# Causal attention: ScalarE lays the exponents' mask into the banks that it has read, and the matmuls add to it

## The chip, the cores and the metric

One core of one Trainium2 chip runs the whole program. The metric is the device time of one execution in microseconds (us); 1857.29 us is the median of three runs of the kernel before (1857.21 to 1857.7).

## The reference

The reference is a decoder of twelve sublayers on `x` of 8 batches x 128 tokens x 256 features; each sublayer ends in a residual and a layer norm. The change touches one of them, the causal self-attention `L2_attn` with 16 heads of 16 features:

```
q, k, v = (h @ W.T + b).reshape(B, S, 16, 16)          # S = 128
scores  = einsum("bqhd,bkhd->bhqk", q, k) / sqrt(16)
scores  = where(tril(ones(S, S)), scores, most negative float)
attn    = softmax(scores, axis=-1)
out     = einsum("bhqk,bkhd->bqhd", attn, v) @ Wo.T + bo
```

## The kernel before, in words

The program runs the sublayers one after the other, each in blocks in which TensorE (PE), VectorE (DVE), ScalarE (ACT) and GpSimd (POOL) have instruction streams of their own, tied by semaphores. `attend` (L683) is the middle block of every plain attention sublayer. It is called with `causal=True` for `L2_attn` alone. There it works through U = 8 units, one for each batch; a unit holds all 16 heads, four in each of four groups of 32 partitions (r = 0 to 3).

PSUM has eight banks. Two (0 and 1) take the scores by query, from which DVE takes row maxima; four (2 to 5) take the exponents, that is the scores by key, transposed, minus their row maximum; bank 7 takes the product with the values. There is one set of each, so units take turns on them.

For unit u the steps are these.

- `score(u, r)` (L758, L762): two matmuls, and one of an identity with `after_row` that adds -1e30 where the key comes after the query. Three of the four calls for a unit wait for DVE; `score(u, 1)` instead waits for `limitsT_ready` of unit u - 1, since ACT must first have read the turned limits out of the same bank.
- `row_maximum` (L903) on DVE, one for each r, and then two small operations (L920, L921) that split the 16 maxima into two bfloat16 pieces.
- `turn_limits(u)` (L767): PE turns the pieces; ACT copies them to SBUF (`piecesT`, L862).
- `exponent(u)` (L777, L781): 16 matmuls of keys against queries into the four banks, then four matmuls of the identity with `before_row`, the mask. It waits until ACT has taken the exponentials of unit u - 1 out of the banks (`probs_ready`).
- `limit(u)` (L789): 16 small matmuls that add the negated maxima.
- ACT: two exponentials of 128 x 1024 each, two banks each, PSUM to SBUF (L871). Later it copies the products with the values (`heads_read`, L857).
- `read(u)` (L805), `turn_read(u)` (L815) on PE, `out(u)` on DVE.

The order on each engine is written out by hand. On PE, turn u of the loop is:

```
turn_limits(u); score(u + 1, 0); score(u + 1, 1); exponent(u); score(u + 1, 2)
limit(u); score(u + 1, 3); turn_read(u - 2); read(u - 1)
```

On ACT, turn u of the loop is:

```
copy piecesT(u); copy heads_read(u - 2); exponentials of u
```

ACT waits for `limitsT_psum(u)` ahead of the first, for `read_psum(u - 2)` ahead of the second and for `exponents_ready(u)` ahead of the third. Each engine runs its own list strictly in that order, so what stands behind a waiting instruction waits too. In the last turns, where there is no unit u + 1, the `score` calls fall away.

`before_row` (L396) is a bfloat16 constant of 128 x 512 in SBUF: 0 where the query is not before the key, -1e30 where it is, four times side by side.

Of the kernel before, what the change touches and what calls it, by code (L numbers as in the profile page):

```python
# [28 lines left out]
P = 128  # L29
# [251 lines left out]
def joined(parts):  # L281
# [16 lines left out]
    "decays_ready", "cb_psum", "mixed_ready", "y_part", "y_copied", "square_ready", "gated_ready", "squares_summed",  # L298
    "sums_ready", "sums_used", "wq_ready", "wT_psum", "wT_ready", "spread_ready",
    "masked_ready", "limits_ready", "limitsT_psum", "limitsT_ready", "exponents_ready", "values_spread",  # L300
    "read_psum", "read_copied", "read_turned",
)


# [378 lines left out]
def attend(p, QT, KT, V, O, heads, causal=False, parts=((0, P),), beside=None):  # L683
# [4 lines left out]
    nc, s, bank = p.nc, p.s, p.bank  # L688
# [4 lines left out]
    U = B * per_b  # L693
# [5 lines left out]
    with ExitStack() as ctx, nc.Block(no_gpsimd_drain=True) as block:  # L699
# [3 lines left out]
        Q1 = sb("Q1", [P, 2, DC, per_row, P])  # L703
# [11 lines left out]
        scores, exponents = bank[0:2], bank[2:6]  # L715
        score_bank = lambda r: scores[(r + 1) % 2]
        turned = scores[0].bitcast(BF16)[:, 0:P]
        group = lambda r: slice(32 * r, 32 * r + 32)

        @block.sync  # L720
        def _(sync):
            sync.dma_start(pick_bits[:, :], p.dram["pick"][:, (np_ - 1) * 4 * P:np_ * 4 * P]).then_inc(s.loaded.up(16), 16)
# [20 lines left out]
        def _(pe):  # L743
# [25 lines left out]
            def exponent(u):  # L769
                b, c0 = u // per_b, (u % per_b) * span  # L770
                pe.wait_ge(s.masked_ready.sem, s.masked_ready.at(b * DC + c0 + span - 1))
                if u:
                    pe.wait_ge(s.probs_ready.sem, s.probs_ready.at(2 * (u - 1) + 1))
                n = per_row * P
                for k in range(span):
                    for r in range(4):
                        nc.tensor.matmul(exponents[r][:, k * n:(k + 1) * n], KT[group(r), c0 + k, b * P:(b + 1) * P],  # L777
                                         Q1[group(r), b % 2, c0 + k, :, :].rearrange("p h q -> p (h q)"), start=(k == 0), stop=False)
                if causal:
                    for r in range(4):  # L780
                        nc.tensor.matmul(exponents[r][:, :], p.c16("ident"), p.c16("before_row"), start=False, stop=False)  # L781

            def limit(u):

                pe.wait_ge(s.limitsT_ready.sem, s.limitsT_ready.at(u))
                for slot in range(4):
                    cols = slice(slot * P, (slot + 1) * P)
                    for r in range(4):
                        ins = nc.tensor.matmul(exponents[r][:, cols], pick_rows[group(r), cols], piecesT[group(r), u % 2, :],  # L789
                                               start=False, stop=(slot == 3))  # L790
                ins.then_inc(s.exponents_ready.up(), 1)

            def read(u):
# [30 lines left out]
            for u in range(U + 2):  # L824
                more, here = u + 1 < U, u < U
                if here:
                    turn_limits(u)
                if more:
                    score(u + 1, 0)
                if u >= 2 and np_ == 2:  # L830
                    turn_read(u - 2)
                if more:
                    score(u + 1, 1)
                if here:
                    exponent(u)
                if more:
                    score(u + 1, 2)
                if here:
                    limit(u)
                if more:  # L840
                    score(u + 1, 3)
                if u >= 2 and np_ == 1:
                    turn_read(u - 2)
                if 1 <= u <= U:
                    read(u - 1)
                if u == U:
                    hold_clock(p, bank[2], 4)

        @block.scalar
        def _(act):  # L850
            nc.scalar.preload_act_table(ACT.Exp)
            def copy_read(u):
                for k in range(np_):
                    act.wait_ge(s.read_psum.sem, s.read_psum.at(np_ * u + k))
                    if u >= 2:
                        act.wait_ge(s.read_turned.sem, s.read_turned.at(u - 2))
                    nc.scalar.copy(heads_read[:, u % 2, k, :, :].rearrange("p h q -> p (h q)"), raw_bank(k)[:, :]).then_inc(s.read_copied.up(), 1)  # L857

            for u in range(U + 2):
                if u < U:  # L860
                    act.wait_ge(s.limitsT_psum.sem, s.limitsT_psum.at(u))
                    nc.scalar.copy(piecesT[:, u % 2, :], turned).then_inc(s.limitsT_ready.up(), 1)  # L862
                if u >= 2 and np_ == 1:
                    copy_read(u - 2)
                if u < U:
                    act.wait_ge(s.exponents_ready.sem, s.exponents_ready.at(u))
                    if u >= 2:

                        act.wait_ge(s.read_psum.sem, s.read_psum.at(np_ * (u - 2) + np_ - 1))
                    for k in range(2):  # L870
                        nc.scalar.activation(PT[:, u % 2, 2 * k:2 * k + 2, :, :].rearrange("p r h q -> p (r h q)"),  # L871
                                             p.psum[:, (2 + 2 * k) * 512:(4 + 2 * k) * 512], ACT.Exp).then_inc(s.probs_ready.up(), 1)
                if 1 <= u <= U and np_ == 2:
                    copy_read(u - 1)

# [2241 lines left out]
```

## Time and profile before

| what | value |
|---|---|
| median of the runs | 1857.29 us |
| span of the profiled execution, core 0 | 1858.0 us, mean granted clock 0.917 |
| busy in the span | PE 1552.8 us (84%), PEld 1122.7 (60%), DVE 1343.7 (72%), ACT 826.8 (44%), POOL 452.8 (24%) |
| instructions | 30112 |
| the causal block | some 60 us of the span, from 1137 us on |

The span is the profiled execution's own time from its first instruction to its last, and no other time of that execution is given; it lies 0.7 us above the median of the runs. PE is the matmuls, PEld the loading of their weights, which runs beside them. L and a number is a line of the kernel. The PE clock is given as the granted share of full speed: 1.00 is the upper of its two levels (2.4 GHz), 0.50 the lower (1.2 GHz). The page's chain of waits covers only the last microseconds of the program, far from the change, so the block is read from the timeline of its engines.

### The profile page before, as it was taken

How to read it: one execution, taken by the hardware profiler on the slowest of the kernel's cores; microseconds unless marked ns; L12 is line 12 of the kernel's file. 1: busy time of each engine (PE TensorE's matmuls, PEld its weight loads, DVE VectorE, ACT ScalarE, POOL GpSimd, SP SyncE). 2: the span in 40 equal slices, each digit the busy share in tenths (PEclk: the TensorE clock that was granted, in tenths of full speed). 3: DMA queues.
4: the chain of work that ended last, by engine and by line, in shares of the span. 5: the costliest groups of instructions: out<-in, count | busy, mean ns of one | idle time of the engine just before them, and what ended most of it. 6: DMA issues, size and time to landing. Idle time of an engine off the chain costs nothing. (4 is left out here: it accounts for less than half of the span.)

```text
span 1858.0 us, 30112 instructions
## 1 busy us (share of the span) xinstructions
PE 1552.8 (84%) x11018; PEld 1122.7 (60%) x11070; DVE 1343.7 (72%) x2274; ACT 826.8 (44%) x1288; POOL 452.8 (24%) x515
## 2 busy tenths in 40 slices
PE   6899999999799897377788678889998768889863
PEld 5678888888695565122366435587775345746631
DVE  3299999999685765699688574557676843658687
ACT  3366667776323453544334321433334312515544
POOL 2233334444151430255113102310000001324200
PEclk8999999999899898688988989999999999998985
DMA  4000000000000000000010011010001310010000
GB/s 154 25 27 20 28 28 28 28 28 15 12 1 11 4 2 15 29 0 0 4 48 2 30 54 63 2 38 9 12 25 31 112 62 32 2 61 2 2 1 23
DMA packets 18150, 49.83 MB, mean 27 GB/s; under 512 B 2035, under 2 KB 8436, under 8 KB 16886
## 3 DMA queue, kind: packets, MB, share of 16 engines
q1 hardware_dynamic: 18038, 48.31, 7.7%
q8 instruction: 74, 1.21, 0.3%
q14 instruction: 38, 0.31, 0.0%
HBM read 47.26 MB, written 1.05 MB: 26 GB/s over the span
## 5 line engine op out<-in xcount | busy, mean ns | idle before, releaser
L2236 DVE SCALAR_TENSOR_TENSOR arena<-psum,arena 128x1016 f32<-128x1016 f32 (+2 forms) x240 | 303.5, 1265 | 36.0 <-ACT arena L2173 30.3
L903 DVE TENSOR_REDUCE limits<-psum 128x4 f32<-128x512 f32 (+2 forms) x256 | 148.2, 620 | 84.2 <-PE psum L758 51.6
L2082 PE MATMUL psum<-ssm_XT_hi,ssm_split 128*128 128x512 f32 x640 | 195.2, 408 | 11.5 <-POOL ssm_split L2041 5.8
L871 ACT ACTIVATE PT<-psum 128x1024 f32<-128x1024 f32 x112 | 108.6, 1021 | 116.3 <-PE psum L789 116.3
L2082 PEld LDWEIGHTS psum<-ssm_XT_hi,ssm_split 128*128 128x128 f32 x640 | 116.5, 192 | 36.7 <-POOL ssm_split L2041 10.7
L2173 ACT ACTIVATE arena<-psum,arena 128x1024 f32<-128x1024 f32 x80 | 89.1, 1114 | 106.5 <-PE psum L2082 105.1
L758 PE MATMUL psum<-K,QR 32*128 32x256 f32 (+1 forms) x320 | 119.7, 453 | 8.1 <-DVE limits L903 5.5
L2040 POOL TENSOR_TENSOR ssm_split<-arena,const 128x256 fp32r<-128x256 f32 x80 | 58.4, 730 | 199.2 <-PE psum L2082 196.3
L2082 PE MATMUL psum<-ssm_XT_lo,ssm_split 128*128 128x512 f32 x320 | 101.0, 397 | 0.0
L427 PE MATMUL psum<-const 128*128 128x512 bf16 x240 | 76.0, 429 | 18.5 <-PEq L610 5.0
L2927 POOL TENSOR_TENSOR fed<-dtx,b_all 128x1024 f32<-128x1024 f32 x16 | 67.3, 4206 | 83.0 <-DVE state L3004 51.6
L1329 ACT ACTIVATE probs_g<-psum,negmax_g 128x128 f32<-128x128 f32 x128 | 45.2, 365 | 86.2 <-PE psum L1286 58.7
L758 PEld LDWEIGHTS psum<-K,QR 32*128 32x128 f32 x320 | 57.0, 206 | 41.7 <-DVE limits L903 19.3
L777 PE MATMUL psum<-Q,KT 32*128 32x256 f32 (+1 forms) x640 | 79.6, 543 | 0.4
L2948 PE MATMUL psum<-read,const 128*128 128x512 f32 x128 | 71.9, 715 | 2.6 <-DVE read L3012 2.6
L805 PE MATMUL psum<-PT,V 128*32 128x128 f32 x2048 | 71.4, 286 | 2.6 <-DVE O L897 2.6
L3004 DVE TENSOR_TENSOR_SCAN state<-decay,fed 128x1024 f32<-128x1024 f32 x32 | 71.5, 2276 | 2.4 <-POOL fed L2927 2.4
L2940 PE MATMUL psum<-bc_parts,selector 96*128 96x512 bf16 x64 | 21.3, 463 | 60.2 <-DVE read L3012 40.0
L2182 ACT ACTIVATE ssm_bc<-arena 128x1024 f32<-128x1024 f32 x56 | 59.4, 1061 | 25.4 <-DVE arena L2236 24.8
L2082 PEld LDWEIGHTS psum<-ssm_XT_lo,ssm_split 128*128 128x128 f32 x320 | 61.1, 191 | 13.8
L2117 PEld LDWEIGHTS psum<-arena,X 128*128 128x128 f32 x512 | 61.8, 192 | 2.5
L805 PEld LDWEIGHTS psum<-PT,V 128*32 128x32 f32 x2048 | 55.4, 114 | 12.9 <-issue 11.7
(484 smaller groups left out, 3725.9 us busy)
## 6 DMA issues: line engine op xcount, KB each, us to landing
expert_mask<-in_expert_masks SPq DMA_DIRECT2D x32, 256.0 KB, 2.9
arena<-in_ssm_in SPq DMA_DIRECT2D x16, 384.0 KB, 2.9
arena<-in_L_xattn SPq DMA_DIRECT2D x1, 5120.0 KB, 16.0
arena<-in_ssm_in SPq DMA_DIRECT2D x16, 256.0 KB, 3.0
arena<-in_L_ffn SPq DMA_DIRECT2D x1, 2592.0 KB, 9.2
arena<-in_L_xattn SPq DMA_DIRECT2D x2, 1280.0 KB, 9.5
arena<-in_L_ffn SPq DMA_DIRECT2D x1, 2176.0 KB, 9.1
ssm_gated<-in_ssm_z SPq DMA_DIRECT2D x4, 512.0 KB, 6.1
```

Source lines behind the costliest of these rows:

```text
L427: p.nc.tensor.matmul(bank[:, :], p.c16("ident"), p.c16("after_row"), start=True, stop=True)
L758: ins = nc.tensor.matmul(score_bank(r)[:, k * n:(k + 1) * n], QR[group(r), b % 2, c0 + k, :], K1[group(r), b % 2, c0 + k, :, :].rearrange( ...
L777: nc.tensor.matmul(exponents[r][:, k * n:(k + 1) * n], KT[group(r), c0 + k, b * P:(b + 1) * P], Q1[group(r), b % 2, c0 + k, :, :].rearrang ...
L805: ins = nc.tensor.matmul(raw_bank(k)[group(r), slot * P:(slot + 1) * P], V[:, b, at:at + 32], PT[:, u % 2, r, slot, :], start=True, stop=True)
L871: nc.scalar.activation(PT[:, u % 2, 2 * k:2 * k + 2, :, :].rearrange("p r h q -> p (r h q)"), p.psum[:, (2 + 2 * k) * 512:(4 + 2 * k) * 51 ...
L903: ins = nc.vector.tensor_reduce(limits[:, u % 2, r, :, k], score_bank(r)[:, :].rearrange("p (h k) -> p h k", h=4)[:, :, lo:hi], AX.X, ALU. ...
L2082: ins = nc.tensor.matmul(bank[tile_bank(r, tile) + half][:, :], w_part(tile, kw, c), x_part(kx, c, slice(half * 512, (half + 1) * 512)), s ...
L2173: nc.scalar.activation(conv[:, (r + tile) % 2, :], tile_psum(r, tile), ACT.Copy, scale=tap_now[:, r, tile, TAPS - 1:TAPS]).then_inc(s.tap_ ...
L2236: ins = nc.vector.scalar_tensor_tensor(out[:, :, ago:], product[:, :, :P - ago], tap, out[:, :, ago:], ALU.mult, ALU.add)
L2927: nc.gpsimd.tensor_tensor(fed[:, 0, :], dtx[:, 0, :], b_all[:, r, :], ALU.mult).then_inc(s.input_ready.up(trips), 1)
L2948: ins = nc.tensor.matmul(bank[2 * c + half][:, :], p.c("ident"), read[:, r, c, cols(half)], start=False, stop=False)
L3004: nc.vector.tensor_tensor_scan(state[:, c, :], decay[:, c, :], fed[:, c, :], 0.0, ALU.mult, ALU.add).then_inc(s.state_ready.up(trips), 1)
```

## The change

The mask reaches the four exponent banks by another way. In unit 0 the four matmuls with `before_row` stand ahead of the products instead of behind them, and they open the accumulation (`start=True`). For units 1 to 7 they are gone: after the exponentials of unit u (for u = 0 to 6) ACT copies `before_row` into the banks it has read, two banks in one instruction of 128 x 1024 (the source is 512 columns, read twice), and signals `mask_laid`. All products of units 1 to 7 are issued with `start=False`, so that they add to what lies in the bank. `exponent(u)` waits for the second `mask_laid` of unit u - 1 in place of its second `probs_ready`. Ahead of each of its two copies ACT waits for its own exponential of the same banks.

```diff
             def exponent(u):
                 b, c0 = u // per_b, (u % per_b) * span
                 pe.wait_ge(s.masked_ready.sem, s.masked_ready.at(b * DC + c0 + span - 1))
-                if u:
+                if u and causal:
+                    pe.wait_ge(s.mask_laid.sem, s.mask_laid.at(2 * (u - 1) + 1))
+                elif u:
                     pe.wait_ge(s.probs_ready.sem, s.probs_ready.at(2 * (u - 1) + 1))
+                if causal and not u:
+                    for r in range(4):
+                        nc.tensor.matmul(exponents[r][:, :], p.c16("ident"), p.c16("before_row"), start=True, stop=False)
                 n = per_row * P
                 for k in range(span):
                     for r in range(4):
                         nc.tensor.matmul(exponents[r][:, k * n:(k + 1) * n], KT[group(r), c0 + k, b * P:(b + 1) * P],
-                                         Q1[group(r), b % 2, c0 + k, :, :].rearrange("p h q -> p (h q)"), start=(k == 0), stop=False)
-                if causal:
-                    for r in range(4):
-                        nc.tensor.matmul(exponents[r][:, :], p.c16("ident"), p.c16("before_row"), start=False, stop=False)
+                                         Q1[group(r), b % 2, c0 + k, :, :].rearrange("p h q -> p (h q)"), start=(k == 0 and not causal), stop=False,
+                                         skip_group_check=causal and u > 0)
...
                         nc.scalar.activation(PT[:, u % 2, 2 * k:2 * k + 2, :, :].rearrange("p r h q -> p (r h q)"),
                                              p.psum[:, (2 + 2 * k) * 512:(4 + 2 * k) * 512], ACT.Exp).then_inc(s.probs_ready.up(), 1)
+                    if causal and u + 1 < U:
+                        for k in range(2):
+                            act.wait_ge(s.probs_ready.sem, s.probs_ready.at(2 * u + k))
+                            nc.scalar.copy(p.psum[:, (2 + 2 * k) * 512:(4 + 2 * k) * 512].rearrange("p (r n) -> p r n", r=2),
+                                           p.c16("before_row").rearrange("p (o n) -> p o n", o=1).broadcast_to([P, 2, 4 * P])
+                                           ).then_inc(s.mask_laid.up(), 1)
```

## Rows read from the trace of the kernel before

**Rows 1.** Stretches: busy us (instructions) per engine, clock, DMA; the block

```profile
1137.00:1200.00 63.00, 55.45 (x669) 33.47 (x678) 30.31 (x67) 21.63 (x32) 16.66 (x31) 0.95 0.01 1
```

**Rows 2.** Timeline (start, us, engine, line, out<-in, [idle before]); PE, unit 4

```profile
1168.89 0.23 PE L767 MATMUL psum<-const,pieces 128*128 128x128 bf16 x1 [0.23 <-DVE pieces L921]
...
1169.80 0.50 PE L758 MATMUL psum<-K,QR 32*128 32x256 f32 x2 [0.25 <-issue]
...
1170.55 1.15 PE L777 MATMUL psum<-Q,KT 32*128 32x256 f32 x16
1171.62 1.04 PE L781 MATMUL psum<-const 128*128 128x512 bf16 x4
1172.59 0.50 PE L758 MATMUL psum<-K,QR 32*128 32x256 f32 x2
...
1173.34 0.40 PE L789 MATMUL psum<-piecesT,pick 32*128 32x128 bf16 x16
...
1176.03 0.23 PE L767 MATMUL psum<-const,pieces 128*128 128x128 bf16 x1 [0.23 <-DVE pieces L921]
```

**Rows 3.** Timeline of ACT, same unit

```profile
1169.15 0.27 ACT L862 COPY piecesT<-psum 128x128 bf16<-128x128 bf16 x1 [0.56 <-PE psum L767]
1169.32 0.59 ACT L857 COPY heads_read<-psum 128x512 f32<-128x512 f32 x1
1173.80 1.94 ACT L871 ACTIVATE PT<-psum 128x1024 f32<-128x1024 f32 x2 [3.89 <-PE psum L789]
```

**Rows 4.** Timeline of DVE, same unit

```profile
1175.44 0.54 DVE L921 TENSOR_TENSOR pieces<-limits,pieces 128x16 bf16<-128x16 f32 x1
```

**Rows 5.** ACT groups by shape: line, op, shapes, count, busy us, mean ns

```profile
L2182 ACT ACTIVATE ssm_bc<-arena 128x1024 f32<-128x1024 f32 x56 | 59.4, 1061 | 25.4 <-DVE arena L2236 24.8
...
L2977 ACT COPY b_all<-psum 128x1024 f32<-128x1024 f32 x16 | 16.2, 1011 | 45.2 <-PE psum L2940 45.2
...
L2673 ACT ACTIVATE distance<-pos_row,before_slot 128x1024 f16<-128x1024 f16 x8 | 9.2, 1148 | 0.3
```

**Rows 6.** Timeline of PE, then of ACT, units 0 and 1

```profile
1144.48 0.29 PE L767 MATMUL psum<-const,pieces 128*128 128x128 bf16 x1 [1.67 <-DVE pieces L921]
...
1145.95 0.79 PE L758 MATMUL psum<-K,QR 32*128 32x256 f32 x2
...
1147.21 2.09 PE L777 MATMUL psum<-Q,KT 32*128 32x256 f32 x16
1149.23 0.61 PE L781 MATMUL psum<-const 128*128 128x512 bf16 x1
...
1151.91 0.40 PE L789 MATMUL psum<-piecesT,pick 32*128 32x128 bf16 x16
...
1142.24 1.94 ACT L871 ACTIVATE PT<-psum 128x1024 f32<-128x1024 f32 x2 [4.38 <-PE psum L789]
...
1152.36 1.94 ACT L871 ACTIVATE PT<-psum 128x1024 f32<-128x1024 f32 x2 [7.30 <-PE psum L789]
```

**Rows 7.** Timeline of PE, then of ACT, units 6 and 7

```profile
1187.64 0.40 PE L789 MATMUL psum<-piecesT,pick 32*128 32x128 bf16 x16
...
1190.19 1.15 PE L777 MATMUL psum<-Q,KT 32*128 32x256 f32 x16
...
1188.09 1.94 ACT L871 ACTIVATE PT<-psum 128x1024 f32<-128x1024 f32 x2 [3.89 <-PE psum L789]
...
1192.69 1.94 ACT L871 ACTIVATE PT<-psum 128x1024 f32<-128x1024 f32 x2 [1.64 <-PE psum L789]
```

**Rows 8.** Stretches of 1 us around the idle PE (clock third from the end)

```profile
1143.00:1144.00 1.00, 0.00 (x0) 0.00 (x0) 0.93 (x3) 1.00 (x2) 1.00 (x3) 1.00 0.00 0
...
1145.00:1146.00 1.00, 1.00 (x4) 0.34 (x3) 0.00 (x0) 0.06 (x1) 0.00 (x0) 0.50 0.00 0
```

**Rows 9.** Two-part attention, same function: a stretch, and PE's longest idle there

```profile
997.00:1004.00 7.00, 5.61 (x113) 4.63 (x113) 6.42 (x20) 3.41 (x6) 3.02 (x6) 1.00 0.01 2
...
998.00 0.50 PE L758 MATMUL psum<-K,QR 32*128 32x256 f32 x2 [1.14 <-DVE limits L903]
```

More of the change, by code:

```diff
@@ L300 @@
     "masked_ready", "limits_ready", "limitsT_psum", "limitsT_ready", "exponents_ready", "values_spread",
-    "read_psum", "read_copied", "read_turned",
+    "read_psum", "read_copied", "read_turned", "mask_laid",
 )
@@ L789, in limit @@
                         ins = nc.tensor.matmul(exponents[r][:, cols], pick_rows[group(r), cols], piecesT[group(r), u % 2, :],
-                                               start=False, stop=(slot == 3))
+                                               start=False, stop=(slot == 3), skip_group_check=causal and u > 0)
                 ins.then_inc(s.exponents_ready.up(), 1)
```

## The prediction

> **What bounds the kernel now.** The change touches one block of the program, so I first read the stretch that holds it: 63 us of 1858, 3% of the span, PE busy 55.45 of them, ACT only 21.63 [rows 1]. Whatever happens there is bounded by that size. Then I read the timeline of one unit on each engine, since the block repeats one pattern: the turned limits of one unit and of the next start at 1168.89 and 1176.03, so a unit takes 7.14 us [rows 2]. Five units in a row agree with this: exponentials from 1152.36 to 1188.09 are 35.73 us, 7.146 each [rows 6, 7].
>
> Inside a unit PE is nearly full. It idles 0.23 us ahead of the turned limits, where DVE's last small operation (1175.44 + 0.54 = 1175.98) releases it 0.05 us later [rows 2, 4]; both engines arrive almost together, but the DVE step itself waits for PE's scores, so PE's list of work sets the pace. ACT has room: it sits idle 3.89 us ahead of the exponentials and 0.56 us ahead of the turned limits [rows 3]. At this level the change looks like work moved from the full engine to the idle one. What decides is where in ACT's order the new work stands.
>
> **What it removes.** The four mask matmuls of a unit hold PE from 1171.62 to 1172.59, 0.97 us [rows 2], in units 1 to 7 (28 matmuls with their weight loads). In unit 0 they only change places with the products. If nothing else bound, the scores behind them, DVE's maxima and all that follows would come 0.97 us earlier, and a unit would take 7.14 - 0.97 = 6.17 us.
>
> **What it adds.** Fourteen ACT copies of 128x1024, two behind the exponentials of each of units 0 to 6. Behind them in ACT's order stands the copy of the next unit's turned limits (`piecesT`), and behind that stands PE: `score(u + 2, 1)` waits for it, and then in PE's order `exponent(u + 1)`, `score(u + 2, 2)` and `limit(u + 1)`, which releases ACT's next exponentials. That closes a loop through ACT that had 0.56 us of slack and now carries two copies more. The new wait of `exponent` itself (`mask_laid`) is over before `piecesT` is copied, so it costs nothing in the middle of the block.
>
> No row shows ACT writing PSUM. The nearest rows of 128x1024 are the copy from PSUM to SBUF, 1011 ns, and the operation from SBUF to SBUF, 1061 ns; the slowest of this shape is 1148 ns, with half-width elements [rows 5]. I take 1.04 us, between the first two, because the source is SBUF as in the one and the operation a copy as in the other. Two exponentials of 1.02 us take 1.94 us together [rows 3], so an instruction behind another starts about 0.10 us before that one ends: exponentials start 0.92 us apart, copies 0.94 us. The bounds of that spacing by these rows are 0.90 and 1.05 us.
>
> The Trainium skill, "ScalarE: Activation LUTs", section "Rules for kernel authors", budgets about 0.3 us for an ACTIVATE and 0.83 ns for an element, an estimate of 1.15 us for such a copy; the rows above are 0.1 us shorter, and with 1.15 us the sum below would come to about +1.0 us. The same page, section "Step-by-step: what each stage is for", has ScalarE faster into PSUM than into SBUF; no row here shows it, and a copy 0.04 us shorter would take 0.6 us off the sum.
>
> **The new loop, from one start of the exponentials to the next.** Two exponentials 1.84, two copies 1.88: `piecesT` starts at 3.72. It takes 0.27 [rows 3] and releases PE after 0.05: 4.04. `score` 1 takes 0.75 (1169.80 to 1170.55), the products 1.07 (to 1171.62), `score` 2 0.75 (1172.59 to 1173.34) [rows 2]: `limit` starts at 6.61. From there to the exponentials is 0.46 (1173.34 to 1173.80) [rows 2, 3]: 7.07 us. That is 0.07 us less than now. So of the 0.97 us that PE gives up, 0.9 us comes back as idle PE waiting for ACT. PE's own list is not the limit: it comes to `score` 1 3.14 us after the exponentials start (1169.80 + 7.14 - 1173.80) [rows 2, 3], 0.90 us before `piecesT` lets it go on.
>
> **The ends.** Unit 1 now runs mostly at the lower clock: PE idled 1.67 us up to 1144.48 and the clock fell from 1.00 to 0.50 [rows 6, 8]. That idle time is untouched, so I keep the fall. `score` 1 comes at 1142.24 + 4.04 = 1146.28 (0.33 later than 1145.95). At the lower clock a `score` takes 1.26 us (1145.95 to 1147.21) and the products 2.02 (to 1149.23) [rows 6]; `limit` starts at 1146.28 + 1.26 + 2.02 + 1.26 = 1150.82, and with 0.60 for it, between 0.46 and twice that, the exponentials at 1151.42, in place of 1152.36: -0.94 us.
>
> Units 2 to 6: five times 7.07 in place of 35.73 us: -0.38.
>
> Unit 7 has no scores to make, so PE goes straight to its products at 1190.19 today, and exponentials follow 4.60 us after those of unit 6 [rows 7]. Here the new wait bites: the second mask copy ends 1.84 + 0.94 + 1.04 = 3.82 us after unit 6's exponentials start; release 0.05, products 1.07, `limit` to exponentials 0.46: 5.40 us. +0.80. The rest of the block hangs on these last exponentials as before.
>
> **Sum:** -0.94 - 0.38 + 0.80 = -0.5 us. On the profiled span that is 1858.0 to 1857.5; on the median, 1857.29 to 1856.8 us. Each 0.01 us of copy spacing counts 14 times, 0.14 us: the spacings 0.90 and 1.05 give -1.1 and +1.0 us, so the forecast's own range is 1856.2 to 1858.3. I call a change within 0.2% (3.7 us, 1853.6 to 1861.0) no change, about what a measurement of this kernel can tell.
>
> **The rivals.**
>
> A. The clock falls in unit 7 as well. PE is ready for the products of unit 7 2.10 us after unit 6's exponentials start (1188.09 to 1190.19) [rows 7] and gets to them at 3.87: 1.77 us idle, as long as the idle time that brought the clock down in unit 1. Against it: in unit 0 PE had no product with the values to make before its gap, here it has. Price: unit 1 took 10.12 us from exponentials to exponentials, 2.97 more than the others [rows 6, 7]; the time would be 1859.8, and more if the lower clock lasts into the epilogue.
>
> B. The other side: writing PSUM is slow. Nothing in the profile prices it from below 1148 ns upward. The kernel gets slower by over 0.2% from a spacing of 1.24 us on (0.30 x 14 = 4.2 us); at twice my figure, 1.88 us, the loop takes 8.95 us and the time is 1856.8 + 13.2 = 1870. Against it: three sources and destinations lie within 14% of each other.
>
> C. The clock falls in the middle of the block, since PE now idles 0.9 us at a time. The loop's PE part would go from 2.57 to 4.54 us, with the slower `limit` 2.2 us more in each of six units: 1870. Against it: the two-part attention, the same function, runs with PE busy 5.61 of 7 us and idle for 1.14 us at a stretch, at 1.00 [rows 9]. PE here would be busy about 5.6 of 7.07.
>
> D. The copies are far shorter than any row, so that PE's 6.17 us bounds: five times -0.98, unit 1 -1.27, unit 7 -0.97: 1850.2 us. It needs a spacing below 0.49 us; a 128x512 copy already takes 0.59 [rows 3].
>
> E. The block ends half a microsecond earlier, or unit 1's fall of the clock is met differently, and a later stretch at the lower clock comes or goes: 3 us either way, 1854 or 1860.
>
> That the change leaves wrong values would not alter its instructions, and so not the time.
>
> **How the numbers follow.** Forecast 0.63, A 0.14, B 0.07, C 0.05, D 0.04, E 0.07. Faster by over 0.2%: D and half of E, 0.08. Slower: B, C and a fifth of A, 0.15. Within 0.2%: 0.77. The range leaves out B, C, D and the far end of A: 1853.8 to 1861.5.
>
> **What would show it.** Right: 4 matmuls of `before_row` at the products' front instead of 32; 14 copies of about 1.04 us; units of about 7.07 us with PE idle some 0.9 us ahead of `score` 1, released by `piecesT`; ACT without idle time ahead of `piecesT`; `exponent(7)` waiting for the copy. Wrong: units near 6.2 us (the loop through ACT does not bind), copies above 1.2 us, or a clock of 0.50 after unit 1.

## The result and the profile after

The kernel became slower: 1872.38 us median (1871.55 to 1873.28) against 1857.26, a ratio of 1.0081 with a 95% interval of 1.0066 to 1.0095. The forecast was 1856.8 us in a range of 1853.8 to 1861.5; the time lies 11 us above that range.

The profiled execution spans 1869.8 us. From the first exponentials of the block to the last it takes 64.53 us (1139.96 to 1204.49), before 50.45 (1142.24 to 1192.69) [rows 6, 7]: 14.1 us more, which is nearly all of the 15.1 us of the medians. The first exponentials come 2.3 us earlier than before in these two profiles, so that the spans differ by 11.8 us (1869.8 against 1858.0). Ahead of them the change touches only the order of unit 0's matmuls; that is worth 0.3 us of the 2.3 (ACT idles 4.07 us ahead of them, before 4.38 [rows 6]).

These are stretches of the kernel after (us; busy us and instructions of PE, PEld, DVE, ACT, POOL; then the granted clock, the DMA share and GB/s):

```profile
1137.00:1142.00 5.00, 3.27 (x42) 2.00 (x41) 2.82 (x6) 2.04 (x3) 2.00 (x4) 1.00 0.00 0
1142.00:1204.00 62.00, 58.58 (x493) 39.15 (x503) 24.98 (x52) 29.14 (x39) 14.08 (x27) 0.50 0.00 1
1204.00:1212.00 8.00, 5.71 (x106) 4.25 (x100) 2.24 (x9) 3.09 (x5) 0.77 (x1) 1.00 0.01 2
```

And two of the kernel before, its low stretch and what follows it:

```profile
1144.00:1151.00 7.00, 6.31 (x26) 2.96 (x27) 1.80 (x3) 0.45 (x2) 0.95 (x2) 0.53 0.01 2
1151.00:1200.00 49.00, 43.71 (x595) 27.64 (x602) 25.17 (x58) 19.16 (x28) 13.98 (x26) 1.00 0.01 1
```

In both kernels the PE clock falls from 1.00 to 0.50 as PE resumes after its idle 1.67 us between units 0 and 1 [rows 6, 8]. Before, it was back within unit 1. After, it stays at 0.50 for 61 us, until it rises in unit 7.

The busy share does not tell the two stretches apart, since PE's list is full in both. After, PE is busy for 58.58 of the 62 us. Of the rest, 0.20 us lies ahead of its resume at 1142.20, 0.42 us is a wait for ACT in unit 1, and 2.82 us are six gaps of 0.47 us where the profile has no record of a matmul of the scores' mask (L762: 25 matmul records, but 32 weight loads). Before, PE is busy for 6.31 of 7 us; 0.48 us lies ahead of its resume, and 0.22 us is such a gap (L781: 29 records for 32 weight loads). The wait in unit 1 after:

```profile
1144.00 0.79 PE L758 MATMUL psum<-K,QR 32*128 32x256 f32 x2 [0.42 <-ACT piecesT L865]
```

The timeline of one unit after, PE and then ACT (they answer to [rows 2, 3]):

```profile
1191.97 0.29 PE L767 MATMUL psum<-const,pieces 128*128 128x128 bf16 x1
...
1193.45 0.79 PE L758 MATMUL psum<-K,QR 32*128 32x256 f32 x2 [0.47 <-issue]
...
1194.71 2.09 PE L782 MATMUL psum<-Q,KT 32*128 32x256 f32 x16
...
1197.69 0.61 PE L792 MATMUL psum<-piecesT,pick 32*128 32x128 bf16 x16
...
1188.30 1.94 ACT L874 ACTIVATE PT<-psum 128x1024 f32<-128x1024 f32 x2 [5.31 <-PE psum L792]
...
1190.12 1.97 ACT L879 CAST psum<-const 128x1024 f32<-128x1024 bf16 x2
...
1192.30 0.27 ACT L865 COPY piecesT<-psum 128x128 bf16<-128x128 bf16 x1 [0.21 <-PE psum L767]
...
1198.36 1.94 ACT L874 ACTIVATE PT<-psum 128x1024 f32<-128x1024 f32 x2 [5.31 <-PE psum L792]
```

A unit takes 10.06 us (1188.30 to 1198.36). ACT's two copies are there (the CAST rows), but `piecesT` does not come straight behind them: it waits 0.21 us for PE. At the lower clock PE's own list is so long that from unit 2 on the loop through ACT does not bind. The 14.1 us split like this: unit 1 8.95 us in place of 10.12 (-1.2), units 2 to 6 49.45 in place of 35.73 (+13.7), unit 7 6.13 in place of 4.60 (+1.5).

The copies by shape, to be set beside [rows 5]:

```profile
L879 ACT CAST psum<-const 128x1024 f32<-128x1024 bf16 x14 | 13.8, 1028 | 0.0
```

### The profile page after: what moved, and what is told of

Read it like the earlier page. It is cut to its first block and busy times, and to the rows that moved or that the text cites. A ratio compares the mean times of both kernels' runs of the same rounds, so it can differ in the third digit from the quotient of the medians.

```text
span 1869.8 us, 30072 instructions
## 1 busy us (share of the span) xinstructions
PE 1565.5 (84%) x10991; PEld 1134.1 (61%) x11042; DVE 1341.7 (72%) x2274; ACT 840.0 (45%) x1302; POOL 453.6 (24%) x515
## 5 line engine op out<-in xcount | busy, mean ns | idle before, releaser
L2091 PE MATMUL psum<-ssm_XT_hi,ssm_split 128*128 128x512 f32 x640 | 194.3, 406 | 11.8 <-POOL ssm_split L2050 5.7
L758 PE MATMUL psum<-K,QR 32*128 32x256 f32 (+1 forms) x320 | 127.2, 480 | 9.1 <-DVE limits L912 5.5
L758 PEld LDWEIGHTS psum<-K,QR 32*128 32x128 f32 x320 | 62.6, 223 | 41.1 <-DVE limits L912 19.3
L782 PE MATMUL psum<-Q,KT 32*128 32x256 f32 (+1 forms) x640 | 85.1, 581 | 0.4
L808 PE MATMUL psum<-PT,V 128*32 128x128 f32 x2048 | 76.5, 299 | 3.0 <-DVE O L906 2.6
```

Source lines behind the costliest of these rows:

```text
L758: ins = nc.tensor.matmul(score_bank(r)[:, k * n:(k + 1) * n], QR[group(r), b % 2, c0 + k, :], K1[group(r), b % 2, c0 + k, :, :].rearrange( ...
L808: ins = nc.tensor.matmul(raw_bank(k)[group(r), slot * P:(slot + 1) * P], V[:, b, at:at + 32], PT[:, u % 2, r, slot, :], start=True, stop=True)
L2091: ins = nc.tensor.matmul(bank[tile_bank(r, tile) + half][:, :], w_part(tile, kw, c), x_part(kx, c, slice(half * 512, (half + 1) * 512)), s ...
```

## The experiments

Three things differ between the two kernels in the block: PE's list is shorter by four matmuls a unit, ACT's list is longer by two copies, and PE waits for the copies. The first four runs separate them, and take away the fall of the clock ahead of unit 1. "Block" below is the time from the first to the last exponentials in the profiled execution. The kernel before, timed beside these runs, had medians of 1857.38 to 1858.25 us.

**Fillers in the idle time ahead of unit 1.** In both kernels, behind `score(1, 3)`:

```diff
                 if more:
                     score(u + 1, 3)
+                if u == 0 and causal:
+                    hold_clock(p, bank[7], 6)
```

The changed kernel with it:

> The changed kernel with six filler matmuls (identity by a constant, 128x512 bf16, into bank 7) in PE's idle 1.67 us between unit 0 and unit 1. Theory W (work): after that idle time the PE clock falls to 0.50, and PE's list without the mask matmuls does not bring it back; if the fall is kept away, the clock stays at 1.00 through the block, units take 7.07 us as in the sum of the prediction, unit 1 too, and the time is 1857.3 - 3.0 (unit 1) - 0.4 + 0.8 = 1854.7 us. Theory L (loop): PE's new wait for ACT's copies, 0.9 us in each unit, brings the clock down by itself; then it falls again within a unit or two, units take 10.06 us as in the changed kernel, and the time is 1868 us or more.

The kernel before with it:

> The kernel before with the same six filler matmuls in the same place. Both theories: unit 1 runs at 1.00 and takes 7.15 us in place of 10.12, all others are as they were: 1857.3 - 3.0 = 1854.3 us. It is the base against which the change is to be read where the clock does not fall.

Measured: 1855.07 us for the changed kernel (ratio 0.9981, 0.9971 to 0.999), 1854.93 for the one before (0.9984, 0.9974 to 0.9993). Both avoid the fall, and without it the change as a whole costs nothing and gives nothing that shows: block 47.76 and 47.47 us. The kernel before with fillers:

```profile
1141.00:1188.00 47.00, 43.47 (x544) 26.20 (x550) 25.83 (x54) 17.89 (x28) 15.56 (x29) 1.00 0.01 2
```

One unit of the changed kernel with fillers, PE then ACT:

```profile
1158.69 0.50 PE L758 MATMUL psum<-K,QR 32*128 32x256 f32 x2 [1.15 <-ACT piecesT L867]
...
1159.44 1.15 PE L782 MATMUL psum<-Q,KT 32*128 32x256 f32 x16
1160.24 0.58 PE L758 MATMUL psum<-K,QR 32*128 32x256 f32 x2
...
1161.07 0.40 PE L792 MATMUL psum<-piecesT,pick 32*128 32x128 bf16 x16
...
1154.66 1.94 ACT L876 ACTIVATE PT<-psum 128x1024 f32<-128x1024 f32 x2 [2.40 <-PE psum L792]
...
1156.49 1.96 ACT L881 CAST psum<-const 128x1024 f32<-128x1024 bf16 x2
...
1158.37 0.27 ACT L867 COPY piecesT<-psum 128x128 bf16<-128x128 bf16 x1
...
1161.53 1.94 ACT L876 ACTIVATE PT<-psum 128x1024 f32<-128x1024 f32 x2 [2.40 <-PE psum L792]
```

This is the loop of the prediction, seen at the upper clock: exponentials, copies, `piecesT` without any wait, PE released by it after 1.15 us of idling, 6.87 us a unit. The products take 0.80 us (1159.44 to 1160.24) where the sum had 1.07, and `score` 2 behind them 0.83 (to 1161.07) where it had 0.75. But theory L has a part in it too. Late in the block the clock fell once more, in unit 6 and behind such a wait for ACT, and came back in unit 7:

```profile
1179.00:1182.00 3.00, 2.69 (x22) 1.78 (x22) 0.90 (x2) 0.74 (x3) 0.00 (x0) 0.82 0.03 5
1182.00:1185.00 3.00, 3.00 (x32) 1.99 (x35) 1.65 (x4) 2.09 (x3) 0.00 (x0) 0.50 0.00 0
...
1188.00:1191.00 3.00, 2.23 (x60) 1.58 (x53) 0.75 (x3) 2.32 (x3) 0.00 (x0) 1.00 0.03 5
```

**No copies.** The changed kernel with ACT's copies and the wait taken out; units 1 to 7 go without the mask, and their products open the accumulation again:

```diff
-                    if causal and u + 1 < U:
-                        for k in range(2):
-                            act.wait_ge(...); nc.scalar.copy(...)
-                if u and causal:
-                    pe.wait_ge(s.mask_laid.sem, ...)
-                elif u:
+                if u:
                     pe.wait_ge(s.probs_ready.sem, ...)
```

> The changed kernel without ACT's copies and without the wait for them; the mask matmuls stay away as well, so the exponents of units 1 to 7 have no mask (the products open the accumulation again). Theory W: PE's list is the changed kernel's, so the clock stays at 0.50 from unit 1 to unit 7, units take some 10 us, set by PE's list, and the time is within 1 us of the changed kernel's 1872. Theory L: without copies PE does not wait for ACT, the clock comes back in unit 1 as before, units take 6.17 us, and the time is 1850 us.

Measured: 1864.03 us (ratio 1.0032, 1.0019 to 1.0044), block 58.23 us. Nobody waits for copies here, and yet the clock stays at 0.50 into unit 6, with units of 10.06 us:

```profile
1144.00:1148.00 4.00, 4.00 (x24) 2.35 (x25) 1.24 (x2) 0.00 (x0) 0.00 (x0) 0.50 0.01 4
...
1184.00:1188.00 4.00, 4.00 (x37) 2.61 (x37) 1.21 (x2) 0.00 (x0) 0.00 (x0) 0.50 0.00 0
1188.00:1192.00 4.00, 3.75 (x42) 2.59 (x43) 2.45 (x7) 2.58 (x4) 2.68 (x5) 0.70 0.00 0
1192.00:1196.00 4.00, 4.00 (x53) 2.81 (x57) 2.63 (x4) 1.27 (x3) 0.00 (x0) 1.00 0.01 4
```

So the copies and the wait are not what keeps it down. That it comes back in unit 6 rather than 7 neither theory had. Of the 8.3 us by which the median lies below that of the kernel after, 6.3 are in the block: 5.9 in units 6 and 7 (6.79 and 3.52 us in place of 10.06 and 6.13), 0.4 in unit 1, where PE does not wait for ACT. The other 2.0 lie outside it, and no run here explains them.

**Copies and masks both.**

```diff
+                if causal and u:
+                    for r in range(4):
+                        nc.tensor.matmul(exponents[r][:, :], p.c16("ident"), p.c16("before_row"), start=False, ...)
```

> The changed kernel with the mask matmuls of units 1 to 7 put back behind the products, so that the mask is added twice; ACT's copies and the waits stay. Theory W: PE's list is the one before, the clock comes back in unit 1 as before; from there units take 7.07 + 0.97 = 8.04 us, and the time is 1857.3 + 0.3 + 5 x 0.9 + 1.8 = 1864 us. Theory L: PE waits for ACT as in the changed kernel, the clock stays at 0.50, units take 10.06 + 1.84 = 11.9 us, and the time is above 1880 us.

Measured: 1871.89 us (ratio 1.0075, 1.0059 to 1.0092), block 62.78 us, between the two figures. The clock does come back in unit 1, as theory W has it, and unit 2 takes 8.04 us, as computed. But then it falls again and again, the first time behind PE's wait for ACT; units 3, 4 and 6 take 9.6 us each. Two stretches around unit 1, two around the second fall, and the wait ahead of that fall:

```profile
1146.00:1150.00 4.00, 4.00 (x22) 1.73 (x22) 0.52 (x1) 0.00 (x0) 0.00 (x0) 0.53 0.02 4
1150.00:1154.00 4.00, 3.09 (x57) 1.98 (x56) 2.20 (x4) 3.17 (x4) 2.68 (x5) 1.00 0.00 0
1160.00:1164.00 4.00, 2.63 (x42) 1.61 (x35) 2.35 (x8) 3.34 (x5) 1.58 (x3) 0.92 0.00 0
1164.00:1168.00 4.00, 4.00 (x23) 1.88 (x23) 0.66 (x1) 0.00 (x0) 0.00 (x0) 0.65 0.01 4
```

```profile
1162.90 0.50 PE L758 MATMUL psum<-K,QR 32*128 32x256 f32 x2 [1.14 <-ACT piecesT L868]
```

The four kernels together: with the mask matmuls in PE's list the clock that fell ahead of unit 1 came back within that unit (the kernel before, this one), without them it did not for five units and more (the kernel after, the one without copies). And falls of their own come behind PE's waits for ACT.

**Which work brings it back.** Two kernels put other work into the list of the changed one, in `score(u, 0)` of units 2 to 7. The first uses matmuls like those removed:

```diff
+                if causal and r == 0 and u >= 2:
+                    for _ in range(4):
+                        nc.tensor.matmul(score_bank(r)[:, :], p.c16("ident"), p.c16("after_row"), start=False, stop=False)
```

> The changed kernel, no fillers between units 0 and 1, but four matmuls more in score 0 of units 2 to 7, identity by a constant, 128 rows, bf16, as the mask matmuls that the change removed (the mask of the scores is added five times). Theory K (kind of work): it was these matmuls that brought the clock back in unit 1, wherever they stand: the clock falls ahead of unit 1 and is back at 1.00 within unit 1 or 2; then units take 6.9 us, the fillers lying in PE's wait for ACT; 1856 us. If the loop through ACT or the place of the masks matters instead, the clock stays at 0.50, PE's list is 1.8 us longer, units take 11.9 us, 1880 us.

The second repeats the scores' own two matmuls of 32 rows three times (`for _ in range(3)` ahead of them, each opening the bank anew).

> The changed kernel, no fillers between units 0 and 1, but six matmuls more in score 0 of units 2 to 7, of the scores' own kind (32 rows of fp32r, the same product made four times), some 2.2 us at the lower clock: as much PE time as the four of the run with 128-row fillers or more. Theory K: work of this kind does not bring the clock back; it stays at 0.50, units take 12.2 us, 1885 us. Theory B (busy): any work that fills PE's list does; then it comes back as with the 128-row fillers, 1856 us.

Measured: 1857.72 us (ratio 1.0, 0.999 to 1.0009) and 1858.28 (1.0002, 0.9992 to 1.0012). The added work takes 1.7 us a unit at the lower clock in the first, and 1.3 in the second, where 2.2 had been expected. Both bring the clock back, some 10 us after its fall where the masks took 7; from unit 3 on, units 3 to 6 take 6.87 us. Stretches of the first, then of the second:

```profile
1148.00:1152.00 4.00, 3.92 (x48) 2.46 (x41) 1.92 (x4) 3.83 (x5) 2.68 (x5) 0.67 0.00 0
1152.00:1156.00 4.00, 4.00 (x46) 2.44 (x45) 2.07 (x3) 1.07 (x3) 0.39 (x2) 1.00 0.00 0
```

```profile
1152.00:1156.00 4.00, 4.00 (x45) 2.88 (x44) 1.87 (x4) 3.62 (x6) 1.87 (x4) 0.73 0.00 0
1156.00:1160.00 4.00, 4.00 (x68) 2.88 (x70) 2.71 (x5) 1.51 (x2) 1.48 (x3) 1.00 0.02 4
```

Theory K is dead: it need not be matmuls of 128 rows. More work in the list did it here, of either kind and in either place. What had been four mask matmuls for the answer's sake had also been the work that brought the clock up. How little of it would do no run shows.

**The masks in unit 1 alone** (the lines of the kernel with both, with `u == 1` in place of `u`):

> The changed kernel with the four mask matmuls put back in unit 1 alone (there the mask is added twice); no fillers. Theory A (amount in unit 1): the clock comes back only if PE's list is long enough while the clock is low, and in the kernel before it was the mask matmuls of unit 1 that did it; then the clock rises at the end of unit 1 as in the kernel before, units 2 to 6 take 6.87 us without masks, and from the first exponentials to the last it is 10.4 + 5 x 6.87 + 5.3 = 50.1 us, the time 1857 to 1858 us. Theory P (every unit needs them): the clock rises after unit 1 and falls again in unit 2 or 3 and stays low for several units, or doesn't rise at all: 1865 us or more.

Measured: 1868.96 us (ratio 1.0058, 1.0041 to 1.0075). Theory A holds for unit 1 and fails for the rest: the clock came back at the end of unit 1 and units 2 and 3 took 6.87 us; then it fell in unit 4, behind another wait for ACT, and stayed down into unit 7:

```profile
1155.00:1170.00 15.00, 11.71 (x166) 8.36 (x173) 8.79 (x20) 9.67 (x15) 5.37 (x10) 1.00 0.01 1
1170.00:1174.00 4.00, 4.00 (x41) 2.78 (x38) 1.56 (x3) 1.35 (x2) 1.32 (x3) 0.58 0.01 4
1174.00:1178.00 4.00, 3.53 (x39) 2.41 (x39) 2.08 (x7) 3.19 (x5) 1.36 (x3) 0.50 0.00 0
...
1194.00:1198.00 4.00, 4.00 (x49) 2.96 (x51) 1.53 (x6) 3.31 (x5) 0.00 (x0) 0.51 0.00 0
```

```profile
1169.03 0.50 PE L758 MATMUL psum<-K,QR 32*128 32x256 f32 x2 [1.15 <-ACT piecesT L868]
```

Both halves of the cause are in this one run: the clock falls behind a wait for ACT, and while PE goes through full units without masks it stays down, for 27 us. The masks as such are not needed: in the kernel with fillers the clock that fell in unit 6 was back after 7 us, in unit 7, whose list has neither masks nor scores.

**Filling the wait.** With the fillers ahead of unit 1, three filler matmuls in `score(u, 0)` lie in the time in which PE waits for ACT.

> The changed kernel with the six fillers between units 0 and 1, and three fillers more in score 0 of units 2 to 7 (the mask of the scores is added four times), which lie in PE's 1.15 us of waiting for ACT and hold up neither the loop nor DVE. If PE's idle time is what brings the clock down in unit 6 of the run without them, the clock stays at 1.00 to the end of the block, units take 6.87 us, the last one 5.2, and the time is some 1.5 us below that run's 1855.1: 1853.5 us. If something else does, unit 6 is slow again and the time stays at 1855.

Measured: 1855.12 us (ratio 0.9981, 0.9971 to 0.999). PE's wait is down to 0.17 us, no unit is slow, and units take 6.87 us throughout (block 46.58, 1.2 less than without). So in these two profiles the fall goes with the wait, in one execution each. The median shows nothing of that 1.2 us: in the two profiles the first exponentials already stand 1.5 us apart (1142.38 and 1140.92), ahead of every edit.

```profile
1160.16 0.50 PE L758 MATMUL psum<-K,QR 32*128 32x256 f32 x2 [0.17 <-ACT piecesT L870]
```

**Taking the wait away.** With the fillers ahead of unit 1, ACT's order is changed: `piecesT` goes between the two copies.

```diff
                     nc.scalar.copy(piecesT[:, u % 2, :], turned).then_inc(s.limitsT_ready.up(), 1)
+                    if causal and u:
+                        lay(u - 1, 1)      # second mask copy of the unit before
...
-                        for k in range(2):
-                            act.wait_ge(...); nc.scalar.copy(...)
+                        lay(u, 0)
```

> The changed kernel with the six fillers between units 0 and 1, and ACT's order changed: the first copy of a unit stays behind its exponentials, the copy of the next unit's turned limits comes next, and the second copy after that. The loop through ACT: the turned limits' copy starts 1.84 + 0.94 = 2.78 us after the exponentials start, before PE comes to score 1 at 3.14, so PE no longer waits there; the second copy ends at some 4.1 us, against 3.89 where the products would start. With the products and score 2 as the run with fillers alone shows them (0.80 and 0.83), a unit takes 4.15 + 0.80 + 0.83 + 0.46 = 6.2 us. If PE's wait for ACT is what brings the clock down late in the block, it stays at 1.00 here: 6 x (6.87 - 6.2) and the 1.5 us of the fall below the 1855.1 of that run, 1850 us. If the missing mask matmuls alone do it, the clock falls in some unit as there: 1852 us.

Measured: 1851.68 us (ratio 0.9965, 0.9951 to 0.9979), block 42.65 us, units of 6.19, the clock at 1.00 through the block. It is faster than the kernel before, by 0.35%, and than the one after. PE, ACT, and a stretch:

```profile
1163.63 0.50 PE L758 MATMUL psum<-K,QR 32*128 32x256 f32 x2
...
1162.30 1.03 ACT L866 CAST psum<-const 128x1024 f32<-128x1024 bf16 x1
...
1163.24 0.28 ACT L873 COPY piecesT<-psum 128x128 bf16<-128x128 bf16 x1
...
1163.40 1.04 ACT L866 CAST psum<-const 128x1024 f32<-128x1024 bf16 x1
...
1141.00:1163.00 22.00, 20.08 (x269) 12.78 (x268) 13.92 (x27) 15.44 (x20) 10.55 (x20) 1.00 0.01 1
```

The same order without the fillers ahead of unit 1:

> The changed kernel with ACT's order changed as in the run with the split copies, but without the fillers between units 0 and 1. Theory A: the clock falls ahead of unit 1 as in the changed kernel and, as PE's list is no longer, does not come back before unit 6 or 7; PE's list sets the pace at 10.06 us for a unit and ACT's order gains nothing; 1868 to 1872 us. If PE's wait for ACT in unit 1 (0.42 us in the changed kernel) is what keeps the clock low, it comes back within unit 1 or 2, units then take 6.19 us, and the time is 1855 us.

Measured: 1868.0 us (ratio 1.0045, 1.0031 to 1.0059). Theory A holds: the order of ACT's list gains nothing while PE's list at the lower clock sets the pace. PE's wait for ACT in unit 1 is gone here, and the clock stays down all the same; in the profiled execution it is back in unit 6, as without copies.

```profile
1150.00:1186.00 36.00, 34.12 (x287) 22.82 (x284) 15.40 (x32) 16.50 (x23) 9.05 (x17) 0.50 0.00 1
```

**The same two, side by side on one chip.**

> The changed kernel with fillers and split copies once more, now on the same chip as the kernel before with the same fillers. If moving the mask to ACT is worth something where the clock holds, this one is below the other by what the block shows: 42.65 us from the first exponentials to the last against 47.47, 4.8 us, 1852 against 1855 to 1857. If the gain is given back behind the block, both are equal.

> The kernel before with the six fillers, on the same chip as the kernel with split copies: 3 us below the kernel before, with units of 7.15 us and the clock at 1.00 through the block.

Measured: 1852.52 us with the split copies (ratio 0.997, 0.9959 to 0.9981) and 1854.35 for the kernel before with fillers (0.9983, 0.9974 to 0.9992). The blocks are 42.64 and 47.45 us, 4.8 apart as before; the medians are 1.8 apart and the intervals overlap. In these two profiles the first exponentials of the kernel with split copies come 3.5 us later (1141.31 and 1137.77), ahead of every difference but unit 0's order, which is worth 0.3 us the other way. That the move of the mask with split copies is worth 4.8 us inside the block is shown. Part of it is given back behind the block: from the last exponentials to the end of the span it takes 666.4 us with split copies in both profiles of it, and 664.7 and 664.8 in those of the kernel before with fillers. The clock is lower there in two stretches, 1200 to 1220 us (0.83 against 0.91) and 1424 to 1446 us (0.69 against 0.77), the same in both pairs; that this is what costs the 1.7 us is likely, but no run holds the clock there. How much of the rest reaches the whole program stays open.

## Why the prediction was wrong

The step that failed is the sum of units 2 to 6, "five times 7.07 in place of 35.73 us: -0.38". It ran them at the upper clock, and so took for granted that the low clock of unit 1 ends within unit 1 as it had before. They took 49.45 us, +13.7, at a granted clock of 0.50. The prediction saw the fall, kept it, priced unit 1 at the lower clock, and named a clock of 0.50 after unit 1 as a sign of being wrong; but none of its rivals has the clock stay down, since it did not ask what had brought the clock back. [rows 6] show what PE did until then: the list of unit 1, with the four mask matmuls that the change removes.

- The copies were sized right: 1028 ns, 1.97 us for two, against 1.04 and 1.98. The bounds from rows of other directions were good ones. The estimate of 1.15 us by the Trainium skill, "ScalarE: Activation LUTs", section "Rules for kernel authors", is 0.12 us above the row; that section gives its 0.3 us for an ACTIVATE whose bias is a pointer operand, which these copies do not have.
- The loop through ACT is there once the clock holds, but at 6.87 us and not 7.07. The products were read from their start to the start of the masks, 1.07 us; followed by `score` instead, they take 0.80, and that `score` 0.83 in place of 0.75. In the kernel after it does not bind from unit 2 on, since PE's list takes 10.06 us.
- Unit 1: -1.2 against -0.94. `score` 1 came 4.04 us after the exponentials, as the sum had it. Unit 7: +1.5 against +0.80, as its products ran at the lower clock (1.93 us busy in place of 1.15). They start 3.93 us after unit 6's exponentials where the sum had 3.87, but that is luck: they come straight behind PE's own list at the lower clock, and the copy that they were to wait for had ended (1202.15 against 1202.29).
- Rival C had the right place and almost the right price, 1870 us, at a chance of 0.05. The price is near by luck: it is six units of the loop through ACT at 2.2 us more each, while in the kernel after PE's own list set the pace. Its mechanism is half of what other runs show: falls do come behind PE's waits for ACT (unit 6 with fillers, units 3, 4 and 6 with both masks and copies, unit 4 with masks in unit 1 alone). In the kernel after no new fall was needed: the one ahead of unit 1 did not end. The precedent against it, the two-part attention at 1.00 with 1.14 us of idling [rows 9], speaks of a clock that is up; it says nothing on whether a low one comes back.
- Rival A did not come about as told: the clock was low in unit 7 already, and rose there. Where the clock had held, PE did idle the 1.77 us that the rival computed; with the four matmuls more in `score(u, 0)` the clock fell to 0.50 behind that idle time, with the waits filled it stayed at 1.00.
- Rivals B and D are out by the copies' row.
- Rival E named a fall in unit 1 that is "met differently", but priced it at 3 us; it cost 14.1.

Not settled: what it is in PE's work that lifts the clock, as its list was full in the stretch that stayed low too; why the clock, once low, rose in unit 7 of the kernel after but in unit 6 of the kernel without copies; and why a fall came behind the wait for ACT in unit 6, unit 3 or unit 4 and not behind the same wait in other units.

## What to carry to other kernels

Before taking work off PE, look for low stretches of its clock nearby, and ask of each not only what brought it down but what brought it up again: work that only costs time at the upper clock may be what ends the lower one. Price the change with the clock held first (a few filler matmuls in the idle time ahead of the fall are a cheap test), and only then the move itself. When work goes to an idle engine, put it behind the short instruction that the busy engine waits for: here, with the clock held, the order of three ACT instructions made the difference between 6.87 and 6.19 us a unit.

## What the runs showed of the hardware

- The granted clock stayed at 0.50 for 61 us while PE went through its list with 0.42 us of idling (kernel after; gaps without a record left out). With 1.3 to 1.8 us of matmuls more in unit 1 it was back at 1.00 after 7 to 10 us, in five kernels. The busy share of PE was no guide to which it would be.
- Six filler matmuls in an idle time of 1.67 us kept the clock at 1.00 over it in both kernels. In one execution it fell behind 1.15 us of waiting (unit 6 of the changed kernel with fillers), after five units with 0.8 to 1.15 us of waiting at 1.00.
- ACT wrote 128x1024 f32 into PSUM from a bf16 source in SBUF, 512 columns read twice, in 1028 ns, beside 1011 ns for a copy from PSUM to SBUF [rows 5].
- Sixteen products of 32 rows hold PE for 1.07 us ahead of a 128-row matmul [rows 2] and for 0.80 us ahead of another of 32 rows (changed kernel with fillers, at 1.00).
